# A sandwich of attention and routed experts on one core: row transfers apart, next tokens transposed later, first projection in halves

### Which function is being tuned?

```python
S, B, H, F, E, K = (256, 4, 128, 512, 8, 2)   # the expert layer; x itself is (16, 256, 128)
scores = jnp.where(causal, scores / jnp.sqrt(jnp.float32(E)), jnp.float32(-jnp.inf))
attn = jax.nn.softmax(scores, axis=-1)
out = jnp.einsum('bhst,bhte->bhse', attn, v)
y = x + heads @ Wo                       # then a layer norm with gamma and beta
...
top_p, top_i = jax.lax.top_k(probs, K)
for e in range(E):
    gate_e = jnp.sum(jnp.where(top_i == e, top_p, 0.0), axis=-1)
    hidden = jax.nn.gelu(xt @ w1[e], approximate=True)
    out = out + gate_e[:, None] * (hidden @ w2[e])
...
x = x + _layernorm(_L0_attn_ref(_layernorm(x, axis=-1), ...), axis=-1)
x = x + _layernorm(_L0_ffn_ref(_layernorm(x, axis=-1), ...), axis=-1)
```

### What was edited?

In step 1 TensorE transposes the next tokens behind `scores(0)` and no longer ahead of it. The four sends of a batch no longer follow each other: the second waits for the batch's second projection in step 1, the third comes behind the reciprocal root of the attention norm, and the fourth waits for the second projection in step 2. In the expert loop a tile's second store waits for the GELU of the tile after the next store's. The very first projection of queries and keys is done as twice six matmuls of 128 columns, not six of 256.

```diff
-            def qk_proj(c, dst=M):
+            def qk_proj(c, dst=M, parts=1):
...
+                n = S // parts
                 for i in range(2):
-                    last = product3(dst[:, i * S:(i + 1) * S], wqk_hi[:, i, cs], wqk_lo[:, i, cs],
-                                    xt_hi[:], xt_lo[:], start=(i == 0))
+                    for h in range(parts):
+                        last = product3(dst[:, i * S + h * n:i * S + (h + 1) * n], wqk_hi[:, i, cs], wqk_lo[:, i, cs],
+                                        xt_hi[:, h * n:(h + 1) * n], xt_lo[:, h * n:(h + 1) * n],
+                                        start=(i == 0 and h == 0))
...
-            qk_proj(0)
+            qk_proj(0, parts=2)
...
-                if u == 1 and there(b, -1):
-                    pe.wait_ge(v_done, 4 * b + 3)
-                    x_transpose(b + 1)
-
                 if more:
                     pe.wait_ge(qk_sb, p + 4)
                     pe.wait_ge(exp_done, p + 1)
                     scores(0)
+
+                    if u == 1 and there(b, -1):
+                        pe.wait_ge(v_done, 4 * b + 3)
+                        x_transpose(b + 1)
                     pe.wait_ge(exp_done, p + 2)
                     scores(1)
...
-            def tail(b):
+            def tail(b, between=None):
                 inverse_root("a", T, att_eps, b + 1)
+                if between:
+                    between()
...
-            def send(r, choices=range(K)):
+            def send(r, choices=range(K), apart=None):
...
                 for k in choices:
                     for t in range(T):
+                        if t and apart:
+                            pool.wait_ge(qk_mm, apart)
                         q.indirect_dma_start(sent, ...)
...
-            def store(n, k):
+            def store(n, k, apart=False):
...
                 for t in range(2):
+                    if t and apart:
+                        pool.wait_ge(sem("gelu"), 2 * n + 6)
+                        q.sem_inc(sem("store_turn"), 1)
                     q.indirect_dma_start(
...
-                    send(b - 3)
+                    send(b - 3, [0], NP * b + 6)
...
-                    tail(b - 1)
+                    tail(b - 1, (lambda: send(b - 3, [1], min(NP * b + 8, NP * B))) if there(b, 3) else None)
...
-                    store(it * RING + k, k)
-            stores(LOOP_END, TILES)
+                    store(it * RING + k, k, apart=True)
+            for n in range(LOOP_END, TILES):
+                store(n, n % RING, apart=n + 2 < TILES)
```

### What did one profiled run look like?

How to read it: one execution, slowest core, us unless ns; L and a number is a source line. 1 busy time by engine, 2 the same in 40 slices (tenths; PEclk the granted TensorE clock), 3 DMA queues, 4 the chain that set the end, 5 groups by cost and what they waited for, 6 DMA issues and landing times.

```text
span 755.8 us, 17641 instructions
## 1 busy us (share of the span) xinstructions
PE 698.9 (92%) x5954; PEld 595.6 (79%) x5955; DVE 564.7 (75%) x1914; ACT 524.8 (69%) x1687; POOL 277.7 (37%) x388
## 2 busy tenths in 40 slices
PE   4899999999999999999999999999978899999954
PEld 3677877788888888888888888888858889999921
DVE  5567889888797988888898988888886665444316
ACT  4777777887787778887787877888764555555515
POOL 3022634232324233232323232332313676555534
PEclk9999999999999999999999999999999999999988
DMA  8520000010000000000000000000020234222155
GB/s 185 184 59 8 9 8 15 17 29 10 22 9 23 8 23 11 21 19 20 22 8 23 8 23 9 22 19 12 16 66 16 65 101 129 73 81 74 50 180 169
DMA packets 43701, 34.88 MB, mean 46 GB/s; under 512 B 10624, under 2 KB 40320, under 8 KB 43616
## 3 DMA queue, kind: packets, MB, share of 16 engines
q1 hardware_dynamic: 37984, 23.81, 11.8%
q0 software_dynamic: 4544, 9.45, 3.5%
q10 hardware_dynamic: 1088, 0.54, 0.3%
HBM read 20.22 MB, written 13.56 MB: 45 GB/s over the span
## 4 chain that ended last, share of the span: by engine, by line
PE 51%; DVE 25%; ACT 14%; issue 4%; DVEq 2%; DMA 2%; POOL 1%; POOLq 0%; SPq 0%; ACTq 0%
PE A L673 9%; PE SC L407 7%; PE PT1O L424 6%; DVE prob L784 5%; ACT prob L1226 4%; PE SC L415 3%; DVE prob L786 3%; ACT prob L1220 3%; PE M L386 3%; DVE nmax L776 3%; PE PT1O L443 3%; PE SC L410 3%; ACT qk L1215 3%; PE M L388 3%; DVE pT L792 2%
## 5 line engine op out<-in xcount | busy, mean ns | idle before, releaser
L1215 ACT ACTIVATE qk<-M 128x512 f32<-128x512 f32 x127 | 76.1, 599 | 97.0 <-PE M L388 97.0
L1226 ACT ACTIVATE prob<-SC,nmax 128x256 f32<-128x256 f32 x256 | 123.8, 484 | 0.0
L424 PE MATMUL PT1O<-pT,v_sb 128*64 128x256 f32 (+1 forms) x1024 | 98.6, 335 | 0.2 <-ACT pT L1231 0.2
L424 PEld LDWEIGHTS PT1O<-pT,v_sb 128*64 128x64 f32 x1024 | 64.1, 138 | 42.1 <-issue 19.0
L1220 ACT ACTIVATE prob<-SC,nmax 128x128 f32<-128x128 f32 x256 | 93.7, 372 | 3.8 <-DVE nmax L776 3.8
L1474 POOL DMA_INDIRECT expert_rows<-v_sb,got x78 | 77.5, 993 | 48.7 <-ACT v_sb L1349 32.3
L784 DVE TENSOR_TENSOR prob<-prob,rden 128x512 f32<-128x512 f32 x128 | 90.0, 703 | 4.4
L776 DVE TENSOR_REDUCE nmax<-SC 128x2 f32<-128x512 f32 x128 | 87.0, 679 | 0.0
L1466 POOL DMA_INDIRECT sent_rows<-rec,slot x64 | 67.0, 1047 | 53.4 <-DVE slot L986 35.2
L386 PE MATMUL M<-xt_hi,wqk_hi 128*128 128x256 f32 x254 | 82.6, 325 | 3.3 <-DVE xt_lo L770 2.4
L407 PE MATMUL SC<-qk 64*128 64x256 f32 x512 | 84.4, 407 | 0.6 <-ACT prob L1226 0.6
(11 more groups left out here) (195 smaller groups left out, 1749.5 us busy)
## 6 DMA issues: line engine op xcount, KB each, us to landing
got<-sent_rows SPq DMA_DIRECT2D x39, 132.0 KB, 2.4
w_in<-expert_rows SPq DMA_DIRECT2D x16, 256.0 KB, 3.8
x_in<-L_attn_x SPq DMA_DIRECT2D x16, 128.0 KB, 2.1
w_in<-L_ffn_w SPq DMA_DIRECT2D x1, 2048.0 KB, 12.0
x_res<-L_attn_x SPq DMA_DIRECT2D x16, 128.0 KB, 2.1
w_sb<-L_ffn_w SPq DMA_DIRECT2D x8, 256.0 KB, 4.4
out<-y_out SPq DMA_DIRECT2D x8, 256.0 KB, 2.1
sent_rows<-pad_rec SPq DMA_DIRECT2D x11, 132.0 KB, 4.4
```

Source lines behind the costliest of these rows:

```text
L424: last = mm(PT1O[k * E:(k + 1) * E, cols], v_sb[:, t, h * E:(h + 1) * E], src[:, par, k, :], start=(t == 0), stop=(t == 1), skip_group_che ...
L1215: a.activation(qk[:, p % 2], src[:].rearrange("p (i s) -> p i s", i=2), ACT.Copy).then_inc(qk_sb, 1)
L1226: return a.activation(prob[:, slot, k, 1:3, :].rearrange("p n t -> p (n t)"), SC[par][:, k, LATE_Q], ACT.Exp, bias=nmax[:, par, 0, k:k + 1 ...
```

### How fast was the old version?

| | before |
|---|---|
| time, median of 3 | 756.47 us |
| the profiled execution's own time | 757.6 us |
| its span | 755.8 us |
| mean granted clock of TensorE | 0.984 |
| TensorE busy (matmuls) | 698.9 us, 92% |
| VectorE busy | 564.7 us, 75% |
| ScalarE busy | 524.8 us, 69% |
| GpSimd busy | 277.7 us, 37% |
| sends, 64 indirect DMAs | 67.0 us on GpSimd |
| stores, 78 indirect DMAs | 77.5 us on GpSimd |

### What did the forecast say?

TensorE's program order was taken to bound the kernel in both places touched. 756.5 - 6 (transposes) + 0.7 (halves) + 0.5 (sends) = 751.7 us; predicted 751.5 us, range 747 to 757.

### Did it help?

New time over old: 1.0027, so close to no change.

The change makes the kernel slightly slower: 758.72 us (756.80 to 759.95, 20 runs) against 756.42 us (754.91 to 758.39, 20 runs), a ratio of 1.0027 with a 95% interval of 1.0019 to 1.0035. The forecast was 751.5 us, in a range of 747 to 757.

A forecast was written before the change was run, and what follows sets the result against it.

The forecast's parts named there:

- 6 us from the transposes: Step 1 of a batch: scores(0) before the token transpose fills TensorE's wait; about 6.5 us over 15 batches, 6 us taken.
- The halves' term: First projection of queries and keys: twelve matmuls, each with its own weight load, instead of six; 0.7 us added.
- by columns: First projection: matmul time follows the columns, so the twelve matmuls take the same 1.3 us in all as before.
- by weight load: First projection: time follows the weight loads, so the twelve matmuls take twice the 1.3 us.
- The sends and the stores: Sends in attention free nothing, stores in an expert tile count zero, as TensorE's matmuls there follow without a gap.
- the small cost: A batch's last send is issued later, some 4 us ahead of the records' copy needing it; 0.5 us added.
- The rival that the prediction named as the strongest: Fourth send delays GpSimd's products or the records' copy, 0.7 us in 13 batches; about 761 us; slower by over 0.3%: 0.10.

### Why was the prediction wrong?

**The main cause of the loss: the first projection in halves.** The whole change costs 2.3 us. The kernel before with the halves alone took 758.54 us against 756.42 us (ratio 1.0027, 1.0015 to 1.0038), the same ratio as the whole change (1.0027); the whole change without the halves took 756.57 us against 756.71 us (0.9996, 0.9986 to 1.0006). At the start of the program ScalarE can't copy the first queries and keys until this projection is done, and stands idle for it, 2.79 us with the halves alone against 1.61 us before. TensorE's matmuls of 256 columns start 0.21 us apart there and 0.12 us apart from some 15 to 16 us on. By that pace it runs at the lower of its two clock levels, 1.2 GHz: they start 0.21 us apart also at 569.65 us in the trace after, where the granted clock is 0.50. The view's own granted clock says 1.00 at the start, so this level is a reading of the pace. Each half matmul, of 128 columns, has its own weight load and starts 0.21 us behind the last, no sooner than one of full width, so six more of them add 6 x 0.21 = 1.3 us. In the traces ScalarE's first copy of queries and keys starts at 12.5 to 12.7 us with the halves and at 11.4 to 11.5 us without. A kernel that does the projection twice in full width, also twelve matmuls, copies at 12.69 us and took 758.43 us against 756.71 us (1.0020, 1.0011 to 1.0030), so between 128 and 256 columns the count of matmuls is what costs, not their width. That doesn't go on to 512 columns: two matmuls of the values' projection in the trace before, with the same kind of weight load and the clock at 1.00, start 0.23 us apart, twice the 0.12 us of 256 columns.

```profile
303.93 0.39 PE L387 MATMUL M<-wv_lo,xt_hi 128*128 128x512 f32 x1
304.16 0.40 PE L388 MATMUL M<-wv_hi,xt_lo 128*128 128x512 f32 x1
```

The Trainium skill's page "TensorE: Matmul & The Clock Gate", section "LDWEIGHTS (loading the stationary operand)", has the time of a weight load go with the columns of the stationary operand alone; the traces agree as far as they go, since the stationary columns are 128 in both widths and each load behind the first is recorded with 0.33 us at the start in both. Its formula gives 107 ns for 128 columns, an estimate that no row here shows: rows of loads overlap, and from start to start it is 0.21 us.

**The step that failed most: 6 us from the transposes.** Before the change TensorE waited, once in each batch, ahead of the transposes of the next tokens until ScalarE had copied the values out; the change has the first scores go ahead of the transposes. The prediction took that wait, 0.46 us a batch, as time on the path, and had the scores move forward by all of it in 15 batches. The size was wrong first: its 7.8 us in 17 waits count the first two batches twice, and on the weight-load rows the waits are 6.3 us in 15. The larger error was that nothing had to be paid for the new order. In a batch from the third on nothing was gained. In the batch whose rows are read here TensorE's stretch from the products with the values to the masks was 3.51 us before and 3.52 us after, and attention from the 17th to the last copy of queries and keys took 473.5 us before, 473.6 us after, and 473.6 us with the transposes alone. Two things in the rows explain it. The wait in that batch was 0.34 us, of which 0.17 us came back as the pause that stands ahead of the scores anyway. The first and the second scores had followed each other without a break, 0.65 us from the start of the one to that of the other; with the transposes between them it is 0.85 us from the first scores to the transposes, 0.20 us more. So 0.34 us was removed and 0.37 us paid for it. Why the first scores take longer ahead of transposes, the rows don't say. Only in the first two batches, where the waits were 1.17 and 0.79 us long, is there a gain: 59.86 us from the third to the 17th copy before, 58.8 us in all three kernels with the transposes moved. That is 1.1 us, not 6, and the median of the kernel with this part alone did not show it (756.39 against 756.42 us, with an interval from 1.1 us faster to 1.0 us slower).

**Whether that 1 us reached the end.** By the trace the whole change without the halves reaches the last copy of attention at 548.05 us, before all other kernels here, and yet its median is level with before (756.57 against 756.71 us). The intervals just reach a gain of 1.1 us, so it may be there unseen. A part may also go through TensorE's clock: the whole change's granted clock, averaged over all its runs, is 0.980 against 0.983. A fit over the 146 timed runs of the eight kernels that list a clock (one constant for each kernel and one slope) gives 0.32 us more for 0.001 less of mean granted clock. At equal clock it puts the halves at +1.5 us, the doubled projection at +1.0 us, the transposes at -0.7 us, the change without halves at -0.8 us and the whole change at +0.9 us, each with a standard error of about 0.25 us; some 1.0 us of the whole change's loss of 2.3 us then goes with its lower clock, and the halves are still the largest part of the rest. This is a relation between runs and not an experiment, and what lowers the clock is not known. Behind attention TensorE has gaps, and its clock falls to the lower level for part of the time: from 549 to 577 us the granted clock was 0.88 before and 0.82 in the trace of the whole change. But it was 0.88 too with the transposes alone and with the change without the halves, so moving the transposes doesn't by itself explain the 0.82, which one trace shows.

**The halves' term was too small.** The prediction had it at 0.7 us, the middle between "by columns" (no cost) and "by weight load" (1.3 us), though the trace before already had matmuls of 128 columns hardly faster than those of 256 where each loads its weights: at the upper clock the transposes of 128 columns start 0.11 us apart (at 559.85 and 559.96 us), matmuls of 256 columns 0.12 us apart. The upper bound was the right reading of the first copy's delay, 1.2 us; the median with the halves alone was 2.1 us above before.

**The sends and the stores: right that they bring nothing, wrong in the small cost.** The kernel with the spread sends alone took 756.47 us against 756.42 us (0.9999, 0.9987 to 1.0010); the 0.5 us that was added for them is not there. The rival that the prediction named as the strongest, a fourth send that holds up the work behind it by 0.7 us in each of 13 batches, would be 9.1 us, and nothing of it is seen: with the whole change GpSimd waits 47.3 us for the projections ahead of 26 sends, and the waits of others for a send stay where they were, 2.4 us once on ScalarE and 1.9 us once on VectorE (2.5 and 2.0 us before). The kernel with the spread stores alone had a ratio of 1.0004 (0.9991 to 1.0016); a late expert tile takes 3.44 us with the whole change as before it.

**What stays open.** The medians put the halves at 2.1 us (1.1 to 2.9) and the doubled projection at 1.7 us (0.8 to 2.3), while the first copy is later by only 1.2 us. The third copy comes at 15.65 to 16.59 us in the five traces without extra matmuls and at 17.16 to 17.39 us in the three with them, also 1.2 us apart on average. The rest may be the clock, which was lower on average in these kernels (0.982 against 0.983), or scatter: at equal clock the fit gives 1.5 and 1.0 us, both within about one standard error of 1.2 us. The runs here don't settle it. It also stays open why scores take 0.20 us longer with transposes behind them, and what lowers the clock of the whole change behind attention.

### What carries over to other kernels?

A wait of the engine that sets the order is a gain only by what is left when the instructions are put in their new places: count the pauses and the overlap between neighbours that the move breaks, on weight-load rows alone, in a batch of the steady part, before multiplying by the number of batches. At the start of a program, where TensorE is at its lower clock and the next engine waits for the first product, a matmul of 128 columns with its own weight load took as long as one of 256 (0.21 us), so cutting 256 columns into halves doubles the time. Where a profiled execution can lie a microsecond off its kernel's median, compare stretches of the traces, and give the end to the medians.

### What did the runs show that was not expected?

Four small blocks of matmuls in another order took the same 3.5 us though a wait of 0.34 us was gone: scores followed by full-height transposes took 0.20 us longer than scores followed by scores. Attention's gain of 1.1 us can't be seen in the medians. In five kernels whose start is programmed alike the third copy of queries and keys starts at 15.65 us in one trace, at 16.10 to 16.24 us in three and at 16.59 us in the kernel before, because the pace of the matmuls doubles at different instructions: from the first scores to the masks it is 12.63 to 14.30 us, 1.67 us, in the earliest, and 12.66 to 15.23 us, 2.57 us, in the latest. The Trainium skill's page "TensorE: Matmul & The Clock Gate", section "What's actually happening", says that the number of matmuls at the lower clock varies from run to run of one kernel; these traces, of five kernels with the same start, agree, with 0.94 us between the earliest and the latest third copy.
